# Cross attentions: q and k part tiles spread through DRAM, in a new order in time

**Profile.** How to read it: one execution, slowest core, us unless ns; L and a number is a source line. 1 busy time by engine, 2 the same in 40 slices (tenths; PEclk the granted TensorE clock), 3 DMA queues, 4 the chain that set the end, 5 groups by cost and what they waited for, 6 DMA issues and landing times. The chain is left out here.

```text
span 4084.4 us, 60069 instructions
## 1 busy us (share of the span) xinstructions
PE 3289.3 (81%) x17920; PEld 2283.0 (56%) x17968; DVE 2243.3 (55%) x7159; ACT 1754.8 (43%) x4986; POOL 698.6 (17%) x615
## 2 busy tenths in 40 slices
PE   7999688696799977757769977772998699788875
PEld 5776455595577754534546544451776465455542
DVE  3445455203444445568877756645233766599984
ACT  4666244022455544431147744440221566555533
POOL 0000232000000012200022223211101221344420
PEclk9999889556899988888879987885999898799985
DMA  2000542132100014310032224320000322000000
GB/s 81 1 0 1 98 64 40 62 124 91 40 1 1 1 24 64 48 32 0 0 101 64 54 40 62 41 48 0 23 23 22 88 54 63 9 6 5 5 0 21
DMA packets 102870, 153.37 MB, mean 38 GB/s; under 512 B 20182, under 2 KB 82525, under 8 KB 97633
## 3 DMA queue, kind: packets, MB, share of 16 engines
q1 hardware_dynamic: 100177, 150.00, 16.8%
q10 hardware_dynamic: 2448, 0.59, 0.1%
HBM read 97.32 MB, written 14.68 MB: 27 GB/s over the span
## 5 line engine op out<-in xcount | busy, mean ns | idle before, releaser
L2470 DVE SCALAR_TENSOR_TENSOR x_res<-l2f_ps_y,l2f_by_e,x_res 128x256 f32<-128x256 f32 x128 | 56.0, 479 | 235.8 <-PE l2f_ps_y L2326 235.7
L2590 POOL TENSOR_TENSOR l3x_e<-l3x_e,l3x_low 128x512 f32<-128x512 f32 x96 | 160.0, 1703 | 139.2 <-DVEq L2779 139.2
L668 DVE CUSTOM_DVE_ANT_0 l1a_s_sb<-l1a_ps_s,causal 128x128 f32<-128x128 f32 (+1 forms) x256 | 81.5, 356 | 154.2 <-PE l1a_ps_s L484 150.6
L602 ACT ACTIVATE l2a_p_sb<-l2a_s_sb,l2a_row_min 128x256 f32<-128x256 f32 x256 | 127.8, 501 | 84.8 <-DVE l2a_row_min L668 80.8
L1232 DVE CUSTOM_DVE_ANT_0 arena<-l1x_ps_s,l1x_nbias 128x256 f32<-128x256 f32 x256 | 94.9, 421 | 123.5 <-PE l1x_ps_s L1090 122.9
L602 ACT ACTIVATE l1a_p_sb<-l1a_s_sb,l1a_row_min 128x128 f32<-128x128 f32 (+1 forms) x256 | 114.5, 448 | 97.8 <-DVE l1a_row_min L668 97.5
L602 ACT ACTIVATE l3a_p_sb<-l3a_s_sb,l3a_row_min 128x128 f32<-128x128 f32 (+1 forms) x256 | 114.1, 447 | 93.6 <-DVE l3a_row_min L668 89.4
L1232 DVE CUSTOM_DVE_ANT_0 arena<-l0x_ps_s,l0x_nbias 128x256 f32<-128x256 f32 x256 | 94.9, 421 | 105.1 <-PE l0x_ps_s L1090 104.3
L658 DVE TENSOR_TENSOR l0a_s_sb<-l0a_s_sb,causal 128x128 f32<-128x128 f32 x256 | 63.4, 289 | 154.9 <-ACT l0a_s_sb L591 154.9
L2658 PE MATMUL l3x_ps_o<-l3x_e,l3x_v 128*32 128x256 f32 x512 | 98.2, 429 | 54.3 <-DVE l3x_e L2752 54.2
L2752 DVE TENSOR_TENSOR l3x_e<-l3x_e,l3x_share 128x512 f32<-128x512 f32 x128 | 140.3, 1152 | 0.8
(11 more groups left out here) (709 smaller groups left out, 8897.4 us busy)
## 6 DMA issues: line engine op xcount, KB each, us to landing
l0f_w<-in_l0f_w_first SPq DMA_DIRECT2D x16, 1024.0 KB, 6.7
l0f_w<-in_l0f_w_second SPq DMA_DIRECT2D x8, 1024.0 KB, 5.7
l0x_qt<-l0x_q_part SPq DMA_DIRECT2D x48, 128.0 KB, 4.0
l0x_kt<-l0x_k_part SPq DMA_DIRECT2D x48, 128.0 KB, 6.2
l1x_qt<-l1x_q_part SPq DMA_DIRECT2D x48, 128.0 KB, 4.4
l1x_kt<-l1x_k_part SPq DMA_DIRECT2D x48, 128.0 KB, 7.1
l2x_qt<-l2x_q_part SPq DMA_DIRECT2D x48, 128.0 KB, 4.8
l2x_kt<-l2x_k_part SPq DMA_DIRECT2D x48, 128.0 KB, 4.8
```

The source lines that it names most:

```text
L602: last = act.activation(to, src, ACT.Exp, scale=-1.0, bias=row_min[:, h % RING, i:i + 1], accum_out=row_sum[:, h % RING, i:i + 1])
L668: last = dve.tensor_tensor_reduce(s_sb[:, h % 2, i, 0:KEYS[i]], ps_s[h % 2][:, i, 0:KEYS[i]], nbias[:, table, i, 0:KEYS[i]], 1.0, 3e38, AL ...
L2590: pool.tensor_tensor(at, at, low[:, :, :], ALU.subtract).then_inc(sub_done, 1)
```

**Starting point.**

| | us |
|---|---|
| median of 3 runs | 4075.97 (4068.78 to 4080.28) |
| the profiled execution, its own time | 4086.13 |
| span of its profile | 4084.4 |
| TensorE (PE) busy | 3289.3 (81%) |
| VectorE (DVE) busy | 2243.3 (55%) |
| ScalarE (ACT) busy | 1754.8 (43%) |
| GpSimd (POOL) busy | 698.6 (17%) |
| granted TensorE clock, mean share of full speed | 0.864 |

**Task.**

```python
Q = (q @ w_q.T).reshape(B, S, N_HEAD, D_K).transpose(0, 2, 1, 3)
K = (k @ w_k.T).reshape(B, S, N_HEAD, D_K).transpose(0, 2, 1, 3)
V = (v @ w_v.T).reshape(B, S, N_HEAD, D_K).transpose(0, 2, 1, 3)
scores = jnp.einsum('bhqd,bhkd->bhqk', Q, K) / jnp.sqrt(jnp.float32(D_K))
scores = jnp.where(mask == 0, jnp.float32(NEG_INF), scores)
attn = jax.nn.softmax(scores, axis=-1)
x = jnp.einsum('bhqk,bhkd->bhqd', attn, V)
x = x.transpose(0, 2, 1, 3).reshape(B, S, D_MODEL)
return x @ w_o.T
...
x = _layernorm(x + _L0_xattn_ref(x, ctx_1024, ctx_1024, ...), axis=-1)
```

**Modification.** The parts of q and of k are stored to a DRAM tensor in one transfer each, and are loaded from there into qt or kt by three transfers: for q each part is read as often as it stands in a row of slots, for k, slots with parts in ascending order are read together, in rows of 8 KB (16 heads of 256 bf16). The loads wait for the store, and the next store waits for the loads. k is now made earlier: 9 steps without rope (offset -6, where it was 3) and 6 steps with rope (-12, where it was -6), and the orders of SyncE and GpSimd follow. With rope the jobs xt and q move two steps up, and VectorE's seven pieces of q are done in four steps instead of seven. The function runs, which the new code calls, is not in the diff:

```diff
--- before.py
+++ after.py
@@ -750,6 +750,17 @@
 BIG = 2.0 ** 100
 
 
+def repeats(parts):
+
+    out = []
+    for at, part in enumerate(parts):
+        if out and part == parts[at - 1]:
+            out[-1][2] += 1
+        else:
+            out.append([at, part, 1])
+    return out
+
+
 class Turns:
 
 
@@ -757,13 +768,13 @@
     PV, OUT = LAG + 5, LAG + 6
     BANKS = 3
 
-    def __init__(self, out_bias, early_k):
+    def __init__(self, out_bias, rope):
         self.at, self.order, self.index = {}, [], {}
-        k_at = -6 if early_k else 3
+        at = {"xt": -2, "q": 0, "k": -12, "v": 7} if rope else {"xt": 0, "q": 2, "k": -6, "v": 8}
         self.first = [("xt", 0, 0), ("q", 0, 0), ("k", 0, 0), ("v", 0, 0)] + [("bias", 0, 0)] * out_bias
         for b in range(B):
             if b + 1 < B:
-                for kind, t in (("xt", 0), ("q", 2), ("k", k_at), ("v", 7)):
+                for kind, t in at.items():
                     if 16 * b + t < 0:
                         self.first.append((kind, b + 1, 0))
                     else:
@@ -821,7 +832,8 @@
     D = 16
     PARTED = D * len(Q_PARTS)
     ROWS = PARTED + 3
-    MOVE = 16 * len(Q_PARTS)
+    MOVE = 16 * len(repeats(Q_PARTS))
+    assert len(repeats(Q_PARTS)) == len(runs(K_PARTS))
     tn = Turns(a.out_bias, a.rope)
     LAG, STEPS, HS = tn.LAG, tn.steps, B * HEADS
     with ExitStack() as ctx:
@@ -872,7 +884,8 @@
         pv_done, o_taken = sem("pv_done"), sem("o_taken")
         job_done, took = sem("job_done"), {"act": sem("act_took"), "dve": sem("dve_took")}
         rm_ready, rm_moved = sem("rm_ready"), sem("rm_moved")
-        made, parted, moved = ({n: sem(f"{n}_{what}") for n in "qk"} for what in ("made", "parted", "moved"))
+        made, parted, stored, moved = ({n: sem(f"{n}_{what}") for n in "qk"} for what in ("made", "parted", "stored", "moved"))
+        scratch = dict(zip("qk", core.dram["spread"]))
         roped = {n: sem(f"{n}_roped") for n in "qk"}
         s_loaded, t_loaded, s_mask, t_mask = sem("s_loaded"), sem("t_loaded"), sem("s_mask"), sem("t_mask")
         stats_ready, rstd_ready, biased = sem("stats_ready"), sem("rstd_ready"), sem("biased")
@@ -922,12 +935,19 @@
         def _(sp):
             def spread(n, to, order, b):
 
+                if b:
+                    sp.wait_ge(moved[n], b * MOVE)
+                sp.wait_ge(parted[n], b + 1)
+                sp.dma_start(scratch[n].rearrange("t p s -> p t s"), part[n][:, :, :, :].rearrange("p t c s -> p t (c s)"))\
+                  .then_inc(stored[n], 16)
                 if b >= 3:
                     sp.wait_ge(t_done, 16 * (b - 2))
-                sp.wait_ge(parted[n], b + 1)
-                for slot, t in enumerate(order):
-                    sp.dma_start(to[b % 3][slot * D:(slot + 1) * D, :, :].rearrange("d (h c) s -> d h (c s)", c=2),
-                                 part[n][:, t, :, :].rearrange("p c s -> p (c s)")).then_inc(moved[n], 16)
+                sp.wait_ge(stored[n], 16 * (b + 1))
+                for slot, first, count in (repeats if n == "q" else runs)(order):
+                    src = scratch[n][first:first + (1 if n == "q" else count)].rearrange("t (d h) s -> t d (h s)", d=D)
+                    if n == "q":
+                        src = src.to_broadcast([count, D, HEADS * S])
+                    sp.dma_start(to[b % 3][slot * D:(slot + count) * D, :, :].rearrange("p h s -> p (h s)"), src).then_inc(moved[n], 16)
 
             def mask_in(b):
 
@@ -952,20 +972,17 @@
             if a.bias == "mask_b":
                 mask_in_t(0)
                 mask_in(1)
-            if a.rope:
-                spread("k", kt, K_PARTS, 1)
+            spread("k", kt, K_PARTS, 1)
             if after:
                 prefetch(core, sp, after, len(core.stages))
             for b in range(B):
                 if b + 1 < B:
                     spread("q", qt, Q_PARTS, b + 1)
-                    if not a.rope:
-                        spread("k", kt, K_PARTS, b + 1)
-                if a.rope and b + 2 < B:
-                    spread("k", kt, K_PARTS, b + 2)
                 if a.bias == "mask_b":
                     mask_in_t(b + 1)
                     mask_in(b + 2)
+                if b + 2 < B:
+                    spread("k", kt, K_PARTS, b + 2)
 
         @block.gpsimd
         def _(pool):
@@ -1009,22 +1026,22 @@
             if a.out_bias:
                 pool.wait_ge(took["act"], tn.taken(("bias", 0, 0)))
                 add_bias(0)
-            if a.rope:
-                part_all("k", 1)
+            part_all("k", 1)
             for b in range(B):
                 if b + 1 < B:
                     if a.out_bias:
                         add_bias(b + 1)
                     if not a.rope:
                         part_all("q", b + 1)
-                        part_all("k", b + 1)
-                    elif b + 2 < B:
-                        part_all("k", b + 2)
                 if a.bias == "mask_b":
                     mask_turned(b)
                     if b + 1 < B:
                         mask_s(b + 1)
-                if b >= 2:
+                if b >= 2 and not a.rope:
+                    rstd_on_pool(core, pool, mv, rstd, stats_ready, rstd_ready, b - 1, QT, (b - 2) * QT)
+                if b + 2 < B:
+                    part_all("k", b + 2)
+                if b >= 2 and a.rope:
                     rstd_on_pool(core, pool, mv, rstd, stats_ready, rstd_ready, b - 1, QT, (b - 2) * QT)
             rstd_on_pool(core, pool, mv, rstd, stats_ready, rstd_ready, B - 1, QT, (B - 2) * QT)
             rstd_on_pool(core, pool, mv, rstd, stats_ready, rstd_ready, B, QT, (B - 1) * QT)
@@ -1282,8 +1299,9 @@
                     minimum(s)
                     if s % 8 == 7:
                         part_minima(s // 16, s // 8 % 2)
-                    if a.rope and 4 <= s % 16 < 4 + SPLITS and s // 16 + 1 < B:
-                        piece(dve, "q", s // 16 + 1, s % 16 - 4)
+                    if a.rope and 2 <= s % 16 < 6 and s // 16 + 1 < B:
+                        for j in range(2 * (s % 16 - 2), min(SPLITS, 2 * (s % 16 - 1))):
+                            piece(dve, "q", s // 16 + 1, j)
                 for j in tn.produced(s - 1, "dve"):
                     take(j)
                 b, t = s // 16, s % 16
@@ -2984,6 +3002,13 @@
 
 
 PARTS_SHAPE = (2, FC, 3, P, S)
+SPREAD_SHAPE = (2, 3, P, 2 * S)
+
+
+def dram_tensors(nc, dram):
+    dram["out"] = nc.dram_tensor("out_tiles", (P, NT, DM), F32, kind="ExternalOutput").ap()
+    dram["parts"] = nc.dram_tensor("parts", PARTS_SHAPE, BF16).ap()
+    dram["spread"] = nc.dram_tensor("spread", SPREAD_SHAPE, BF16).ap()
 
 
 def store_stage(core):
@@ -3027,8 +3052,7 @@
         value = np.ascontiguousarray(value)
         arrays[f"in_{name}"] = value
         dram[name] = nc.dram_tensor(f"in_{name}", value.shape, mybir.dt.from_np(value.dtype), kind="ExternalInput").ap()
-    dram["out"] = nc.dram_tensor("out_tiles", (P, NT, DM), F32, kind="ExternalOutput").ap()
-    dram["parts"] = nc.dram_tensor("parts", PARTS_SHAPE, BF16).ap()
+    dram_tensors(nc, dram)
     build(nc, dram, list(STAGES))
     got = run_bass_kernel_spmd(nc, [arrays], core_ids=[0]).results[0]["out_tiles"]
     return got.transpose(1, 0, 2).reshape(B, S, DM)
```

**After the run.** New time over old: 1.0386, so slower.

| | us |
|---|---|
| median before | 4077.94 (4068.78 to 4080.28, 4 runs) |
| median after | 4233.77 (4230.20 to 4236.29, 4 runs) |
| ratio after to before | 1.0386, 95% interval 1.0367 to 1.0404 |
| the profiled execution after: span, granted clock | 4233.4, 0.854 |

The kernel became slower by 156 us, outside the range that was forecast. All of it lies in the three stages that were changed. The feed-forward stages behind them begin 59.8, 108.2 and 150.3 us later than before (780.7, 1926.1 and 2887.1 us against 720.9, 1817.9 and 2736.8), so l0x took 60 us more, l1x 48 and l2x 42.

The account below looks back on a forecast made before the run. TensorE was taken as busiest in the cross attentions, held up by 127 us of waits on transfers. 68 us of waits plus 10 of clock less 15 at stage starts gave 4018, shaded to 4028 us, range 3985 to 4090.

Parts of the forecast that it names:

- from engine time to waiting time: Cross attentions: at the self-attention's DRAM rate, a batch's transfers take 9.4 us instead of 13, so TensorE waits 68 us less.
- The waits on the minima: Row minima (rturn) landing in qt before the turned scores, three cross attentions: half of 113.6 us of TensorE waits goes.
- the order in time: Cross attentions: k made a good half batch earlier splits the transfer block in two; q comes earlier in the rope stage.
- late q in the third stage: TensorE's 13.7 us of waits on late q parts in the rope stage should go; most of it was counted.
- The starts of the stages: Each stage begins with two stores landing in turn before their loads: about 5 us a stage, 15 us lost.
- The counter-case: Two blocks hit both halves' minima: 5.7 us at some 14 places, 80 us a stage instead of 38; 4140 us; slower 0.17.
- The clock: After such waits TensorE runs slow, 0.61 us where 0.38 is usual for the pair; some 10 us come back.

**Why the prediction was wrong.**

**The main cause.** The forecast was about 60 us faster (4028 us); the kernel took 4233.8 us, 156 us more than before. The change reads q from DRAM with a source of 3 (or 2) copies x 16 rows, and such transfers ran on three of the 16 DMA engines at most: a share of 0.19 and 60 GB/s while nothing but q's loads and the rest of a store was under way, against 0.91 and 179 GB/s for k's loads of the same rows and bytes. The same kernel with q loaded by six plain transfers of 16 rows showed a share of 0.98 (a store included) and took 4014.0 us. The shape of the loads so cost 220 us, 195 of which are more waits of TensorE: 151 on the row minima, 28 at the starts of the stages, 16 on the q of the second batch. Leaving a gap between k's parts, so that k too was read as 3 x 16 rows, put k's share at 0.19 and added 189 us to that faster kernel.

The Trainium skill has this in DMA: Bandwidth & Descriptors. Its section "Why a DMA increments its semaphore by 16 and not by 1" says that a transfer takes the largest number of engines up to 16 that divides the slowest dimension, other than one of size 1, of both sides; its section "Rules for kernel authors" says that a leading broadcast of c copies confines a transfer to c engines at most. The traces agree, with 3.0 engines (0.19 of 16) for q here and again for k with the gap.

**The step that failed: from engine time to waiting time.** The prediction took the rate at which a self-attention stage loads through DRAM, 244 MB per ms of engine time, and gave q and k of a batch 9.4 us where the old way took 13 (9.7 us, if the batch is the 2.36 MB that the profile counts). The engine time did fall: in the stage of layer 0 the queue of these transfers used 97.9 us of all 16 engines (27.9% of 351 us, 26.39 MB, masks and weights included) where it had used 123.0 (42.4% of 290, 20.13 MB). But such a sum says how long TensorE waits only if a load is dealt to all engines, and q's was dealt to three: five microseconds of its loads moved 60 GB/s. The waits on the minima, which were to fall from 113.6 us to half, rose to 222.4 us.

**With all engines at work the gain in DMA time was small.** With six plain loads of q the stage of layer 0 used 119.8 us of engine time through DRAM (41.3% of 290 us, 26.28 MB) against 112.8 us for the same order with direct transfers (38.9%, 20.14 MB). The rate of all that this stage moves was 219 MB per ms, not 244, and the store's bytes took up what the longer rows gave. In the stages of layers 1 and 2 it was a little less through DRAM, 100.5 against 108.0 and 99.8 against 103.1 us.

**What held: the order in time.** The prediction said that making k earlier would break the block of transfers in two, that with the higher rate this would halve the minima's waits, and that the 13.7 us on late q in the third stage would go. The new order alone, with the old direct transfers, took 3987.1 us, 91 us less than before; its minima waited 55.5 us instead of 113.6, and the late q was gone. So the halving needed no higher rate. Some 21 of the 91 us show in none of these waits nor at the starts, and were not traced. The sum of the three parts is: the order gives 91 us, the way through DRAM in that order takes 27 back, and q's load on three engines takes 220. With q on all engines the kernel took 4014.0 us, near the 4028 that were forecast, but not by the forecast's terms: the order alone gave 91 us, and the way through DRAM took 27 of them back.

**The starts of the stages.** The prediction added 5 us a stage for the two stores in turn. Measured are 10.1 us a stage with the change (77.2 against 46.9 us in all), and 2.9 us against the new order alone once q loads on all engines (49.4 against 40.7). So 5 us were ample for loads on all engines. The rest goes with k's store, which was issued behind q's loads: in the first batch of the first stage it landed after 15.4 us in the change and after 5.7 with q on all engines.

**The counter-case.** It was said that minima in both halves of each batch would wait as long as now behind long rows, 80 us a stage instead of 38, giving 4140 us. Its size came close to what the change did: the minima waited 75.6, 74.3 and 72.5 us in the three stages. (42 us more in each of three stages are 126 us, so that 4140 was low for its own figures.) But its reason, long rows in both halves, does not give these waits by itself. With q on all engines, in the same order and with the same long rows, both halves wait too, at 16 places in each of the first two stages, but 1.8 us on average. Waits of 10 us and more for the minima came only with transfers on three engines, as for q in the change and for k with the gap (11.2 us at most, 4202.9 us).

**The clock.** The prediction gave 10 us back because TensorE runs at its lower clock behind a wait. The 0.61 us that it set against 0.38 us for a pair of products is the row of the mask's product; the pair itself took 0.63 us there. The granted clock over the execution fell from 0.864 to 0.854 with the change and rose to 0.878 with the order alone. What it is worth by itself was not measured.

**What to carry to other kernels.**

Before counting on a rate for a transfer, look at the outermost count of its two sides. Three copies of 16 rows are 48 rows to a reader, but ran on three engines, while the engine time of the stage fell from 123.0 to 97.9 us; the number of transfers is the cheaper thing to spend, and six plain loads were 220 us faster than three repeated ones. A DMA share of a few sixteenths while a transfer is alone is the sign to look for. And a change made of several parts should be priced part by part: here an order worth 91 us was hidden under two other edits.

**What was not expected of the hardware.**

A 12 KB transfer on ScalarE's queue suffers from a 768 KB load on SyncE's queue, and the more the fewer engines the load runs on: in the stage of layer 0 the wait for it was 11.3 us at most behind q on three engines and 4.5 us behind q on all of them, though the few engines leave 13 idle. (The longest wait of the latter kernel, 6.1 us, came behind 3 MB of weights for the next stage.) The 12 KB go as 48 pieces of 256 B and three of 4 B. Two such transfers of the change's trace, in the DMA view (packets, MB, share): where nothing else is under way, all 51 packets start between 513.90 and 514.30 us; where they meet q's load, the 51 of a later transfer are spread from 530.70 to 537.50 us:

```profile
q10 hardware_dynamic: 51, 0.01, 13.8%
...
q10 hardware_dynamic: 51, 0.01, 0.9%
```

In the second many pieces start 0.32 us behind each other (530.73, 531.05, 531.37 us), and one 8 KB piece of q's load takes 0.31 us. So they seem to take turns, one small piece and one large, on the engines that both use; the trace names no engine, and no run moved the minima to others.

Rows of 8 KB from DRAM, on all engines, were hardly cheaper than pieces of 1 KB from SBUF to SBUF once the store is counted (320 against 324 us of engine time in the three stages together).
